# Three tiles instead of two share the pass over the arriving weights, and the weights wait for the first inputs

## The edit

Tile 2 joins tiles 0 and 1 in the pass over the arriving weights; the iterations begin at tile 3. The projections of tiles 0 and 1 both move into the iteration of tile 3. GpSimd issues its first weight block only when x of tiles 0 to 3 and the k table of tile 2 (the last transfer of ScalarE's queue) are in. SyncE's queue now loads only x and the first table; ScalarE's queue loads constants and the other tables. The buffers that a third tile needs lie in wp_sb, so the four loads of the projection weights are issued one by one as those come free (order 0, 1, 3, 2). A second copy of x of tile 4 goes to zacc, so that its norm needs no free x buffer. Some small buffers move into mask and wp_sb, the vector of ones is written at the end, and the table array is laid out by partition first.

```diff
     for nb in range(NB):
-        order += [(nb, 0), (nb, 1)]
-    for i in range(2, NT + 2):
+        order += [(nb, 0), (nb, 1), (nb, 2)]
+    for i in range(3, NT + 2):
...
# SyncE
-            E.dma_start(out=x_sb[0][:], in_=d_x[0]).then_inc(S["x_in0"], 16)
-            E.dma_start(out=cst[:], in_=d_cst).then_inc(S["cst"], 16)
-            E.dma_start(out=ident[:], in_=d_ident).then_inc(S["cst"], 16)
-            E.dma_start(out=tri[:], in_=d_tri).then_inc(S["cst"], 16)
-            E.dma_start(out=tabq[:], in_=d_tabs[0, 0]).then_inc(S["tabq_in"], 16)
-            E.dma_start(out=tabk[:], in_=d_tabs[0, 1]).then_inc(S["tabk_in"], 16)
-            E.dma_start(out=x_sb[1][:], in_=d_x[1]).then_inc(S["x_in1"], 16)
-            E.dma_start(out=tab1[:, 0:1024], in_=d_tabs[1, 0]).then_inc(S["tab1_in"], 16)
-            E.dma_start(out=tab1[:, 1024:2048], in_=d_tabs[1, 1]).then_inc(S["tab1_in"], 16)
-            for t in range(2, 4):
+            for t in range(3):
                 E.dma_start(out=x_sb[t][:], in_=d_x[t]).then_inc(S[f"x_in{t}"], 16)
+            E.dma_start(out=tab0, in_=d_tabs[0].rearrange("p q n -> p (q n)")).then_inc(S["tab0_in"], 16)
+            E.dma_start(out=x_sb[3][:], in_=d_x[3]).then_inc(S["x_in3"], 16)
...
# GpSimd
+            E.memset(nhalf[:], -0.5).then_inc(S["cset"], 1)
+            for t in range(4):
+                E.wait_ge(S[f"x_in{t}"], 16)
+            E.wait_ge(S["tabk_in"], 16)
             for nb in range(6):
                 load_w(nb)
-            E.memset(nhalf[:], -0.5).then_inc(S["cset"], 1)
             E.wait_ge(S["cset"], 1)
             ln1(0)
             ln1(1)
...
             for nb in range(6, NB):
                 load_w(nb)
-            for j in range(4):
-                load_wp(j)
+            ln1(3)
+            E.wait_ge(S["qr"], 1)
+            E.wait_ge(S["kr"], 1)
+            load_wp(0)
             gn(0)
+            ln1(4)
+            gn(1)
+            E.wait_ge(S["qr"], 2)
+            E.wait_ge(S["kr"], 2)
+            E.wait_ge(S["a_mm"], A_SEQ[(11, 0)] + 1)
+            E.wait_ge(S["kv_mm"], 4)
+            load_wp(1)
+            E.wait_ge(S["gg"], 2)
+            E.wait_ge(S["mask"], 8)
+            load_wp(3)
+            E.wait_ge(S["tg_mm"], 2)
+            load_wp(2)
+            gn(2)
+            ln2(0)
+            ln2(1)
...
# TensorE, in the iteration of tile 3
                 block_qkvg(i, 10)
-                scores(i, 0)
-                block_qkvg(i, 11)
-                scores(i, 1)
-                if i == 2:
+                if i == 3:
                     block_proj(0, 0)
                     block_proj(0, 1)
                     tg(1, 0)
                     tg(1, 1)
+                scores(i, 0)
+                block_qkvg(i, 11)
+                scores(i, 1)
+                if i == 3:
+                    block_proj(1, 0)
+                    block_proj(1, 1)
+                    tg(2, 0)
+                    tg(2, 1)
...
# ScalarE
+            E.dma_start(out=ident[:], in_=d_ident).then_inc(S["cst"], 16)
+            E.dma_start(out=cst[:], in_=d_cst).then_inc(S["cst"], 16)
+            E.dma_start(out=tri, in_=d_tri).then_inc(S["cst"], 16)
+            E.dma_start(out=tab1, in_=d_tabs[1].rearrange("p q n -> p (q n)")).then_inc(S["tab1_in"], 16)
+            E.dma_start(out=tabq[:], in_=d_tabs[2, :, 0]).then_inc(S["tabq_in"], 16)
+            E.dma_start(out=tabk[:], in_=d_tabs[2, :, 1]).then_inc(S["tabk_in"], 16)
             E.wait_ge(S["cst"], 48)
```

More of the change, by code:

```diff
@@ L29, in a_order @@
     for nb in range(NB):
-        order += [(nb, 0), (nb, 1)]
-    for i in range(2, NT + 2):
+        order += [(nb, 0), (nb, 1), (nb, 2)]
+    for i in range(3, NT + 2):
         if i < NT:
             order += [(nb, i) for nb in range(4)]
-        if i >= 3:
+        if i >= 4:
             order += [("p0", i - 2), ("p1", i - 2)]
         if i < NT:
-            order += [(nb, i) for nb in range(4, NB)]
-        if i == 2:
+            order += [(nb, i) for nb in range(4, NB - 1)]
+        if i == 3:
             order += [("p0", 0), ("p1", 0)]
+        if i < NT:
+            order += [(NB - 1, i)]
+        if i == 3:
+            order += [("p0", 1), ("p1", 1)]
     return order
-PZ, PQK, PG = 4, 3, (0, 1, NT - 1)
+PZ, PQK, PG = 5, 4, (0, 1, 2, NT - 1)
 def t_order():
-    order = [("z", 0), ("z", 1), ("q", 0), ("k", 0), ("q", 1), ("k", 1), ("z", 2), ("g0", 0), ("g1", 0),
-             ("z", 3), ("q", 2), ("k", 2), ("g0", 1), ("g1", 1)]
+    order = [("z", 0), ("z", 1), ("z", 2), ("q", 0), ("k", 0), ("q", 1), ("k", 1), ("k", 2), ("q", 2),
+             ("z", 3), ("g0", 0), ("g1", 0), ("z", 4), ("q", 3), ("k", 3), ("g0", 1), ("g1", 1),
+             ("g0", 2), ("g1", 2)]
     order += [("y", t) for t in range(4)]
@@ L133, in build_nc, with zT_of, qn_of, kn_of @@
     cB = A("cB", [128, 8], F32)
[L134 to L142, removed]
-    tab1 = zacc[:].bitcast(BF16)
+    ct = wp_sb[:, 14, 160:176].bitcast(F32)
+    sm = mask[:, 128:168]
+    zb = mask[:, 168:176]
+    nsum = mask[:, 176:177]
+    gb = mask[0:64, 178:180]
+    idx = mask[:, 180:182].bitcast(I32)
+    tab0 = wp_sb[:, 0:2, :].rearrange("p k n -> p (k n)")
+    qn0, kn0, qn1, kn1, zT0, kr0 = [wp_sb[:, r, :] for r in range(2, 8)]
+    v0 = wp_sb[:, 8:10, :].rearrange("p k n -> p (k n)")
+    ao0 = wp_sb[:, 10:12, :].rearrange("p k n -> p (k n)")
+    gate0 = wp_sb[:, 12:14, :].rearrange("p k n -> p (k n)")
+    tab1 = zacc[:].bitcast(BF16)
+    def zT_of(t):
+        return zT0 if t == 0 else zT[t % 2][:]
+    def qn_of(t):
+        return (qn0, qn1)[t] if t < 2 else qn[:]
+    def kn_of(t):
+        return (kn0, kn1)[t] if t < 2 else kn[:]
+    def kr_of(t):
+        return kr0 if t == 0 else kr[t % 2][:]
+    def v_of(t):
+        return v0 if t == 0 else v_sb[:, t % 2, :]
+    def gate_of(t):
+        return gate0 if t == 0 else gate[:, t % 2, :]
+    def ao_of(t):
+        return (ao0, ao1[:])[t] if t < 2 else ao
     xs2 = ([w_sb[:, t // 2, (t % 2) * 4:(t % 2) * 4 + 4, :].rearrange("p k n -> p (k n)").bitcast(F32)
@@ L178, in build_nc @@
     names += [f"x_in{i}" for i in range(4)] + [f"xp_out{i}" for i in range(4)]
-    names += ["tabq_in", "tabk_in", "tab1_in"] + [f"xq_in{t}" for t in range(28)]
+    names += ["tabq_in", "tabk_in", "tab0_in", "tab1_in", "x4c"] + [f"xq_in{t}" for t in range(28)]
     def a_free(n):
@@ L275, in tr_g @@
                                       in_=ao[:, h * 1024:(h + 1) * 1024]).then_inc(S[f"ggT{h}"], 16)
[L277 to L281, removed]
+            E.wait_ge(S["kr"], 2)
+            E.dma_start(out=zacc[:], in_=d_x[4]).then_inc(S["x4c"], 16)
+            E.wait_ge(S["qr"], 3)
+            E.dma_start(out=tabq[:], in_=d_tabs[3, :, 0]).then_inc(S["tabq_in"], 16)
+            E.wait_ge(S["kr"], 3)
+            E.dma_start(out=tabk[:], in_=d_tabs[3, :, 1]).then_inc(S["tabk_in"], 16)
+            for i in range(3, NT):
                 if i >= PQK:
@@ L292, in _ @@
                 if i + 1 < NT:
-                    E.dma_start(out=tabk[:], in_=d_tabs[i + 1, 1]).then_inc(S["tabk_in"], 16)
+                    E.dma_start(out=tabk[:], in_=d_tabs[i + 1, :, 1]).then_inc(S["tabk_in"], 16)
                 if PZ <= i + 1 < NT:
                     tr_z(i + 1)
+                if i == 3:
+                    store_xp(0)
+                    load_x(4)
                 if i - 2 < 28:
@@ L371, in _ @@
                 load_w(nb)
-            for j in range(4):
-                load_wp(j)
+            ln1(3)
+            E.wait_ge(S["qr"], 1)
+            E.wait_ge(S["kr"], 1)
+            load_wp(0)
             gn(0)
-            for i in range(2, NT + 2):
+            ln1(4)
+            gn(1)
+            E.wait_ge(S["qr"], 2)
+            E.wait_ge(S["kr"], 2)
+            E.wait_ge(S["a_mm"], A_SEQ[(11, 0)] + 1)
[9 more added lines that the diff above has]
+            ln2(1)
+            for i in range(4, NT + 2):
                 if i + 1 < NT:
@@ L442, in tk @@
                 E.wait_ge(S["kr"], t + 1)
-                transposes("k", t, kr[t % 2], "tk_mm")
+                transposes("k", t, kr_of(t), "tk_mm")
             def tg(t, h):
                 E.wait_ge(S["gg"], 2 * t + h + 1)
-                transposes(f"g{h}", t, ao[:, h * 1024:(h + 1) * 1024], "tg_mm")
+                transposes(f"g{h}", t, ao_of(t)[:, h * 1024:(h + 1) * 1024], "tg_mm")
             def ty(t):
@@ L476, in outputs @@
                     mm = E.matmul(PO[p % 2][:, hh * 256:(hh + 1) * 256], sT[:, h * 128:(h + 1) * 128],
-                                  v_sb[:, t % 2, h * 256:(h + 1) * 256], start=True, stop=(t == 0))
+                                  v_of(t)[:, h * 256:(h + 1) * 256], start=True, stop=(t == 0))
                     if t > 0:
@@ L490, in state @@
                     mm = E.matmul(PO[p % 2][:, hh * 256:(hh + 1) * 256],
-                                  kr[t % 2][:, h * 128:(h + 1) * 128],
```

(179 more changed lines are left out.)

96 lines of the change are left out of this document (52 added, 44 removed).

## The computation

```python
x = x + attn(layernorm(x))     # then: x = x + ffn(layernorm(x)), one of 8 experts per sequence

def attn(h):
    q, k, v = split(h @ W_qkv)             # 1024, 1024, 2048 columns
    q, k = rotary(q), rotary(k)            # tables by position
    ret = (q @ k.T * 128**-0.5 * decay_mask) @ v   # 8 heads, causal
    ret = (ret - mean) * rsqrt(var + eps)  # per head, 256 columns
    return (silu(h @ W_g) * ret) @ W_proj
```

## Where the time went without the edit

| | before |
|---|---|
| median of 3 runs | 1155.29 us (1153.3 to 1156.4) |
| profiled execution | 1154.21 us, span of the slowest core 1152.7 us |
| TensorE (PE) busy | 1052.3 us, 91% of the span |
| VectorE (DVE) busy | 739.6 us, 64% |
| ScalarE (ACT) busy | 400.9 us, 35% |
| GB/s moved in the last four of 40 slices of the span | 297, 233, 258, 327 |
| weight blocks on GpSimd's queue | 12 of 1024 KB, median 28.4 us from issue to landing |
| largest single waits of TensorE up to 220 us | 24.2 us for the load of tri, 24.9 us for z_sb, then 7.7 us in three waits for w_sb |

### One profiled run, no edit

One profiled execution on the slowest core, in us unless ns is written; L12 is line 12 of the kernel. 1 busy time (PEld: TensorE's weight loads), 2 busy tenths in 40 slices (PEclk: granted clock), 3 DMA queues, 4 the chain that ended last, 5 costly groups with the idle time before them and its releaser, 6 DMA issues.

```text
span 1152.7 us, 19238 instructions; the slowest of 8 cores (1147.4 to 1152.7 us)
## 1 busy us (share of the span) xinstructions
PE 1052.3 (91%) x5563; PEld 534.4 (46%) x5666; DVE 739.6 (64%) x1833; ACT 400.9 (35%) x725; POOL 159.7 (14%) x250
## 2 busy tenths in 40 slices
PE   0287899999999999999999999999999999998686
PEld 0143444455544444445544545555444444454542
DVE  0143566666676676777766666666667677764487
ACT  1053423333333333333333333333333333336392
POOL 1021011111111111111111111111111111110100
PEclk9999999999999999999999999999999999999697
DMA  9889533434444444444433333433444444329668
GB/s 153 180 139 167 97 100 81 87 91 88 99 98 102 102 101 101 102 101 95 85 97 92 88 79 92 100 90 93 102 101 101 101 102 101 65 38 297 233 258 327
DMA packets 181588, 136.15 MB, mean 118 GB/s; under 512 B 155630, under 2 KB 155758, under 8 KB 179440
## 3 DMA queue, kind: packets, MB, share of 16 engines
q1 hardware_dynamic: 178992, 117.61, 39.4%
q0 software_dynamic: 2496, 17.31, 9.4%
HBM read 82.46 MB, written 31.46 MB: 99 GB/s over the span
## 4 chain that ended last, share of the span: by engine, by line
PE 84%; DMA 8%; DVE 2%; issue 2%; ACT 1%; POOL 1%; SPq 0%; DVEq 0%; ACTq 0%; POOLq 0%
PE PA L404 53%; PE PA L419 18%; DMA x<-x 4%; DMA w_sb<-wqkvg 4%; PE PO L476 2%; PE PO L479 2%; PE PO L490 2%; PE PS L599 2%; PE PS L463 1%; PE PT L429 1%; PE PO L617 0%; ACT v_sb L1090 0%; PE PA L617 0%; DMA wp_sb<-wd_d,idx 0%; DVE aog L712 0%
## 5 line engine op out<-in xcount | busy, mean ns | idle before, releaser
L404 PE MATMUL PA<-w_sb,zT 128*128 128x512 bf16 x2991 | 708.9, 380 | 13.6 <-DMA w_sb<-wqkvg 7.7
L404 PEld LDWEIGHTS PA<-w_sb,zT 128*128 128x128 bf16 x3072 | 298.0, 98 | 313.0 <-issue 14.1
L419 PE MATMUL PA<-wp_sb,aog 128*128 128x512 bf16 x1002 | 224.3, 379 | 2.7 <-ACT aog L977 1.6
L992 ACT ACTIVATE v_sb<-PA,dneg 128x256 bf16<-128x256 f32 x128 | 60.7, 475 | 347.8 <-PE PA L404 347.8
L768 DVE TENSOR_TENSOR sT<-PS,mask 128x512 bf16<-128x512 f32 x64 | 44.2, 691 | 171.7 <-PE PS L463 171.7
L419 PEld LDWEIGHTS PA<-wp_sb,aog 128*128 128x128 bf16 x1024 | 100.1, 98 | 115.6 <-issue 1.6
L999 ACT ACTIVATE gate<-PA 128x512 bf16<-128x512 f32 x128 | 76.3, 597 | 155.6 <-PE PA L404 153.8
L698 DVE BATCH_NORM_STATS2 gst<-aog 128x6 f32<-128x256 bf16 x128 | 54.4, 425 | 94.8 <-ACT aog L1010 94.8
L761 DVE SCALAR_TENSOR_TENSOR U<-U,dc,PO 128x256 bf16<-128x256 bf16 x240 | 99.2, 473 | 2.1 <-PE PO L490 2.0
L1010 ACT ACTIVATE aog<-PO 128x512 bf16<-128x512 f32 x128 | 75.5, 592 | 0.9 <-PE PO L479 0.5
L712 DVE TENSOR_SCALAR aog<-aog,gmv,grs 128x256 bf16<-128x256 bf16 x256 | 68.4, 342 | 1.2 <-POOL grs L344 1.2
(11 more groups left out here) (144 smaller groups left out, 875.8 us busy)
## 6 DMA issues: line engine op xcount, KB each, us to landing
x<-x SPq DMA_DIRECT2D x32, 512.0 KB, 3.9
xp<-x SPq DMA_DIRECT2D x28, 512.0 KB, 2.7
w_sb<-wqkvg POOLq DMA_DIRECT2D x12, 1024.0 KB, 28.4
w_sb<-xp SPq DMA_DIRECT2D x24, 512.0 KB, 17.5
out<-w_sb SPq DMA_DIRECT2D x24, 512.0 KB, 3.6
tabq<-tabs SPq DMA_DIRECT2D x31, 256.0 KB, 3.0
tabk<-tabs SPq DMA_DIRECT2D x31, 256.0 KB, 3.2
wp_sb<-wproj POOLq DMA_DIRECT2D x4, 1024.0 KB, 38.9
```

The costliest lines, as they stand in the source:

```text
L404: mm = E.matmul(PA[n % 3][:], zT[t % 2][:, k * 128:(k + 1) * 128], w_sb[:, nb, k, :], start=(k == 0), stop=(k == KF - 1))
L419: mm = E.matmul(PA[n % 3][:], ggT[:, vt * 128:(vt + 1) * 128], wp_sb[:, vt, h * 512:(h + 1) * 512], start=(vt == 0), stop=(vt == 15))
L992: E.activation(v_sb[:, t % 2, h * 256:(h + 1) * 256], PA[n % 3][:, 0:256], AF.Copy, scale=dneg[:, h:h + 1])
```

## Expected

TensorE, short of data in the opening, idles 60 us up to 110 us; about 30 at the start plus 6 to 8 in the stage would remain, a gain of 22 to 24 us: 1131 us, range 1121 to 1145.

## On the chip

The edit saved 1.8% of the run time.

| | before | after |
|---|---|---|
| median | 1154.3 us (4 runs, 1153.3 to 1156.4) | 1133.87 us (4 runs, 1133.55 to 1134.6) |
| span of the profiled execution's slowest core | 1152.7 us | 1132.2 us |
| TensorE busy | 1052.3 us (91%) | 1063.0 us (94%) |
| weight blocks, median from issue to landing | 28.4 us | 37.0 us |

The ratio is 0.9822, with a 95% interval from 0.9805 to 0.9839: 20.4 us faster by the medians. Before was measured once more beside the changed kernel, so its median moved from 1155.29 to 1154.3 us. The busy times of the two whole spans are not compared further on: the profile of before lacks some hundred matmul records, such as 81 of the 3072 of its largest group.

A forecast was written before the change was run, and what follows sets the result against it.

The forecast's parts named there:

- The start of the pass: Opening: after six weight issues by GpSimd and three norm chains of about 3.9 us each, the first block starts at about 31 us.
- The seven transfers of 512 KB: Opening: with small constants about 3.8 MB go first, taking 12 to 16 us; the weights start at about 17 us.
- The end of the pass: Opening pass: TensorE finishes three tiles near 108 to 112 us, where the kernel before has finished two.
- The forecast's own sum for the weights: Opening: twelve weight blocks, 12.6 MB at 165 GB/s, need 76 us without the earlier gap and end near 98 us.
- Idle time up to 110 us: TensorE in the opening: about 30 us idle at the start and 6 to 8 in the stage, against 60.
- The waits inside the pass: TensorE's idle time in the stage after the first block starts: 6 to 8 us.
- What is saved here should reach the end almost whole.: Behind the opening TensorE is nearly full, so the opening's gain of 22 to 24 us should reach the end almost whole.
- The late projection weights: After the opening: loading the projection weights late may cost a little; no size given.
- The other side: Gate ten microseconds later, TensorE waiting in every block, tile 3 waiting for projection weights: about 1160 us; slower 0.05.

## Review

### Why the prediction was right, and which of its steps were not

The kernel became 20.4 us faster (1154.3 to 1133.87 us, ratio 0.9822), and 1131 us had been forecast, with 1121 to 1145 as the range. The reason given, a third tile's products done in time that TensorE had spent idle, was right. The part that the wait plays was not seen.

The parts of the change were tried in kernels where plain copies stand in place of the transfers that transpose the later tiles; with this alone the kernel before took 1154.98 us where it had taken 1155.35.

**The main cause.** Two things together made the gain, and the third part of the change took some of it back. With the new order of the queues alone (x first on SyncE's queue, constants and tables on ScalarE's), two tiles and no wait, the kernel was 11.0 us faster than the kernel before. With the third tile as well, and still no wait, it was 24.05 us faster: the third tile, with all that goes with it (the moved projections and buffers, the later loading of the projection weights, the new layout of the tables), is worth the other 13. These two were run on different chips, each beside the kernel before. With the wait too, which holds the weights back until x and the tables are in, as the change has it, it was 20.2 us faster: the wait costs 3.8 us. The wait added alone to the kernel before, with two tiles, saved 5.6 us. A third tile with the old order of the queues was not run, so 11 and 13 are what the two bring in this sequence.

**Why the third tile pays.** A weight block came most often after six to seven microseconds. Two tiles need 3.6 us for a block's products, so with two tiles, the old order and the wait TensorE stopped for weights ten times in twelve blocks, 17.4 us in all, though it had started at 26.4 us. Three tiles need 5.2 us, and the transposes, scores, outputs and states between the blocks fill the rest: in the changed kernel TensorE waited 2.7 us for weights, and its busy time from 31 to 62 us was 30.85 of 31 us.

**The start of the pass, forecast at 31 us.** It came at 31.95 us. The seven transfers of 512 KB that go first were forecast to be in, and the weights to start, at about 17 us. The last was in at 17.3 us and the first weight block was issued at 17.9; the z of the three tiles then followed 3.8 us apart.

**The end of the pass, forecast at 108 to 112 us.** It came there, at 109.56 us (TensorE's timeline: the last block of tile 2, then the first of tile 3):

```profile
107.39 1.89 PE L458 MATMUL PA<-w_sb,zT 128*128 128x512 bf16 x8
...
109.56 1.89 PE L458 MATMUL PA<-w_sb,zT 128*128 128x512 bf16 x8
```

The forecast's own sum for the weights has a slip: 76 us from 17 us on end at 93 us and not at 98 as it says. The last block landed at 101.0 us. Nothing hung on it, as the last block that TensorE had to wait for was in at 88.7 us.

**Idle time up to 110 us, forecast at 36 to 38 us instead of 60.** It was 32.8 us instead of 60.2, so 27.4 us were saved where 22 to 24 had been reckoned. The waits inside the pass had been put at 6 to 8 us and were 3.8.

**"What is saved here should reach the end almost whole."** This step failed. Of the 27.4 us, 21.4 were left when the projection of tile 3 began, from which on both kernels do the same (before, then after), and 20.5 at the end of the span.

```profile
223.08 7.07 PE L419 MATMUL PA<-wp_sb,aog 128*128 128x512 bf16 x32
201.64 7.07 PE L473 MATMUL PA<-wp_sb,aog 128*128 128x512 bf16 x32
```

Some of the difference can be named. One more tile has its z, q, k and gated output transposed on TensorE instead of by transfers: 424 such products of 128 x 128 instead of 384, at 0.45 us for eight 2.2 us. VectorE's update of the state U holds up the first outputs in the iteration of tile 3 by 0.85 us, which is new. After the idle opening, and again after a wait of 3.5 us for U, TensorE's blocks took 3.62 and 3.41 us instead of 1.89 and 1.73; the kernel before has such slow stretches too, and by its trace they come to about 3 us above the usual durations, against about 5 us in the changed kernel: some 2 us more. Behind the wait for U the granted clock stood at its lower level (0.50 from 129.3 to 133.2 us); behind the idle opening the profile gives it as 1.00, so what slowed the blocks there is not shown. The tail behind the last projection is 1.1 us longer. That leaves less than 1 us that no row accounts for. These sizes are read from the two traces; no run took them one by one. The overshoot in idle time and this loss cancelled, so the total was nearer than its terms.

**The wait.** The forecast counted the late weights as the means by which x came in early. They are one such means (with the wait alone, in the old order, two tiles started at 26.4 us), but with the new order they are not needed: three tiles with this order and no wait had z of tile 2 at 22.9 us, against 30.1 with the wait, and the kernel took 1131.3 us instead of 1135.1. There x comes in early because it no longer stands behind constants and tables in one queue. The transfers of the kernel before show why that queue was so slow (from 6 to 46 us; per queue: packets, MB, share of the 16 engines' time):

```profile
q0 software_dynamic: 764, 5.60, 88.5%
q1 hardware_dynamic: 755, 1.20, 11.0%
```

Both queues had work all the time and moved nearly the same number of packets, but a packet of weights carried 7.3 KB (5.60 MB by 764) and one of SyncE's queue 1.6 KB. So the 256-byte rows of ident and tri and the 2 KB rows of the tables (32 and 256 KB in 128 rows each), which stood ahead of x of tiles 1 and 2, each took the place of a packet of x. The Trainium skill states under DMA: Bandwidth & Descriptors, in Queues, rings and completion order, that each transfer engine takes turns between the queues that have work, one packet at a time. The trace agrees in the equal numbers, 764 and 755; the page's packet may hold several descriptors, and how many of the trace's packets make up a turn is not shown here. With three tiles, the new order and no wait, the two queues of SyncE and ScalarE together moved 1109 of 1765 packets in the same stretch (461 and 648, against 654 of weights), so x had turns of its own.

**The late projection weights**, feared as a cost, cost nothing: no wait of TensorE in the changed kernel names them.

**The other side**, a slower kernel because the fixed order makes TensorE wait in every block, did not come: its waits for VectorE and ScalarE inside the pass were 0.9 us in all.

### What to carry to other kernels

While weights arrive, compare the time between two blocks with the work that stands ready for one: if the engine is done sooner, more work per block pays, and an earlier start pays little (here a start 24 us sooner gave 5.6 us). Before weights are held back for the sake of a small input, put that input first on a queue of its own; here that gave what the wait was for, and the wait on top of it cost 3.8 us. A saving at the start is to be followed to a point where both kernels run in step (here the projection of tile 3), because work that the change moves onto the busy engine is paid there.

### What the runs showed of the hardware

With two tiles, the new order of the queues and no wait, the granted clock fell in the middle of the pass, where TensorE waited 10.2 us for k, whose table had landed late. Two long stretches of this run, and two short ones at the end of that wait and right behind it (the clock is the third figure from the end):

```profile
31.00:62.00 31.00, 14.53 (x68) 6.67 (x68) 7.95 (x16) 6.60 (x11) 2.64 (x5) 0.83 1.02 188
62.00:110.00 48.00, 43.74 (x249) 22.53 (x250) 20.54 (x64) 22.76 (x41) 5.31 (x9) 0.96 1.01 171
...
50.00:54.40 4.40, 0.01 (x1) 0.04 (x2) 3.98 (x9) 0.00 (x0) 0.00 (x0) 0.50 1.02 175
54.40:59.00 4.60, 4.60 (x17) 2.12 (x18) 1.73 (x4) 1.11 (x2) 0.53 (x1) 0.50 0.99 171
```

The means of 0.83 and 0.96 hold times at the lower level, 0.50, which is 1.2 instead of 2.4 GHz; in the changed kernel and in the kernel before both long stretches stood at 1.00. So some waits also make the blocks behind them slower: a pair of blocks took 5.83 us behind the wait for k, and 5.30 us behind a wait of 2.3 us for weights, where 3.61 is usual. With two tiles, the old order and the wait before the weights, where TensorE waited for weights ten times, the two stretches stood at 0.89 and 0.93. This had not been in any reckoning. With two tiles and the new order it did not move the end of the pass, as TensorE still waited 1.0 us for the last weight block.
